# Cross-attention scores and logits of heads h and h+8 in two 64-row tiles of TensorE

## What was changed

Heads h and h+8 now stand in one stack slot: head h on partitions 0 to 56, head h+8 on partitions 64 to 120. Each stack holds 48 block rows, 6 mask rows and 3 maximum rows, and no zero rows. The score and logit matmuls of the two heads alternate between the two row tiles and write to the two PSUM banks. Each pair of heads waits once, for both readers of the pair before. Every read of a stack, every mask row and every move of maxima is issued once per row tile. The GpSimd fill with zeros goes, and the VectorE fill with ones covers the whole k stack. The order of heads, the columns of the row maxima and the picking matrices follow; three entries of the step table move.

```diff
@@ -49,11 +49,14 @@
 BLOCKS = len(Q_PART)
 ROWS1 = BLOCKS * HD
 MASK_ROW = BLOCKS * XD
-ROWS2 = 96
+ROWS2 = MASK_ROW + BLOCKS
 ROWS2M = ROWS2 + 3
+ROW_TILE = 64
+SLOTS = XH // 2
 
 
 HEAD_GROUPS = [[0, 2, 4, 6], [1, 3, 5, 7], [8, 10, 12, 14], [9, 11, 13, 15]]
+SLOT_OF = [0, 2, 1, 3, 4, 6, 5, 7]
 W_CHUNKS = 12
 W_COLS = 512
 HALF_FROM = 7
...
@@ -93,14 +96,14 @@
-    "V_PAD 0":   [-9.66, 8.22, 25.52, 43.59],
+    "V_PAD 0":   [-12.62, 8.22, 25.52, 43.59],
-    "V_PAD 1":   [-12.62, 14.01, 31.74, 47.69],
+    "V_PAD 1":   [-9.66, 14.01, 31.74, 47.69],
...
@@ -121,7 +124,7 @@
-    "DOWN 2":    [33.34, 50.16, 69.2, 79.53],
+    "DOWN 2":    [33.34, 50.16, 67.0, 79.53],
...
@@ -181,9 +184,18 @@
     return b + max(0, b - HALF_FROM) + half + 1
 
 
-def turned_heads(b, half):
+def turned_units(b, half):
 
     return (half * XH // 2, XH // 2) if b >= HALF_FROM else (0, XH)
+
+
+def max_col(b, u):
+
+    g, r = divmod(u, 2)
+    slot = SLOT_OF[g]
+    if b >= HALF_FROM:
+        return 16 * (slot // 4) + 8 * r + 2 * (slot % 4)
+    return 16 * r + 2 * slot
 
 
 def schedule(engine):
...
@@ -297,8 +309,8 @@
         ms1, rg = sb("ms1", [P, 2 * H]), sb("rg", [P, 2 * H])
         bn1, mv1, ve1, rstd1 = sb("bn1", [P, 2, 6]), sb("mv1", [P, 2, 2]), sb("ve1", [P, 2]), sb("rstd1", [P, 2])
         xv_s = sb("xv_s", [P, 512])
-        q_st = [sb(f"q_st{k}", [ROWS2M, XH, D], BF16) for k in range(2)]
-        k_st = [sb(f"k_st{k}", [ROWS2M, XH, D], BF16) for k in range(2)]
+        q_st = [sb(f"q_st{k}", [P, SLOTS, D], BF16) for k in range(2)]
+        k_st = [sb(f"k_st{k}", [P, SLOTS, D], BF16) for k in range(2)]
         v_pad = [sb(f"v_pad{k}", [P, 2, XH, 32]) for k in range(3)]
         row_max = [sb(f"row_max{k}", [P, 2 * XH]) for k in range(2)]
         max_r = sb("max_r", [2 * XH, P])
...
@@ -378,7 +390,7 @@
         dve_chain, pool_chain = sem("dve_chain"), sem("pool_chain")
 
         W_LOADS, LATE_LOADS = 3, 9
-        STACK_DMAS = 16 * (2 + 2 * len(RUNS))
+        STACK_DMAS = 16 * 2 * (2 + 2 * len(RUNS))
 
         def up_bank(n, f):
 
...
@@ -398,6 +410,15 @@
                     a = 3 - blocks if last_parts else 0
                     sp.dma_start(dst[first * dim:(first + blocks) * dim, heads, :],
                                  dram[a:a + blocks, :, heads, :].rearrange("a d h t -> (a d) h t")).then_inc(done, 16)
+
+            def stack_tiles(dst, dram, slots, last_parts, done):
+
+                for r in range(2):
+                    for first, blocks in RUNS:
+                        a = 3 - blocks if last_parts else 0
+                        row = ROW_TILE * r + first * XD
+                        sp.dma_start(dst[row:row + blocks * XD, slots, :],
+                                     dram[a:a + blocks, :, r, slots, :].rearrange("a d s t -> (a d) s t")).then_inc(done, 16)
 
             def load_w_attention():
                 sp.dma_start(wq_s[:, :, :], wq.rearrange("(c d) e -> d c e", c=DC)).then_inc(wq_in, 16)
...
@@ -523,30 +544,32 @@
                     sp.wait_ge(logit_mm, XH * (b - 2) + (half + 1) * (XH // 2))
                 if b == 0:
 
-                    sp.wait_ge(stacks_made, 6)
+                    sp.wait_ge(stacks_made, 2)
                     sp.wait_ge(mask_wr, 16 * 2 * len(RUNS))
-                heads = half_heads(half)
+                slots = half_slots(half)
                 for st, which in ((k_st[b % 2], 1), (q_st[b % 2], 0)):
-                    sp.dma_start(st[MASK_ROW:MASK_ROW + BLOCKS, heads, :],
-                                 mask_dram[which, :, b, :].unsqueeze(1).to_broadcast((BLOCKS, XH // 2, D))).then_inc(stacked[b % 2][half], 16)
+                    for r in range(2):
+                        row = ROW_TILE * r + MASK_ROW
+                        sp.dma_start(st[row:row + BLOCKS, slots, :],
+                                     mask_dram[which, :, b, :].unsqueeze(1).to_broadcast((BLOCKS, SLOTS // 2, D))).then_inc(stacked[b % 2][half], 16)
                 sp.wait_ge(xk_wr, 32 * (b // 2 + 1))
-                stack_rows(k_st[b % 2], xk_dram[b % 4], XD, heads, True, stacked[b % 2][half])
+                stack_tiles(k_st[b % 2], xk_dram[b % 4], slots, True, stacked[b % 2][half])
 
             def stack_q(b, half):
                 if b >= 2:
                     sp.wait_ge(logit_mm, XH * (b - 2) + (half + 1) * (XH // 2))
-                if b == 0:
-                    sp.wait_ge(stacks_made, 6)
                 sp.wait_ge(xq_wr, 32 * (b // 2 + 1))
-                stack_rows(q_st[b % 2], xq_dram[b % 4], XD, half_heads(half), False, stacked[b % 2][half])
+                stack_tiles(q_st[b % 2], xq_dram[b % 4], half_slots(half), False, stacked[b % 2][half])
 
             def maxT(b, half):
 
-                first, heads = turned_heads(b, half)
+                first, units = turned_units(b, half)
                 sp.wait_ge(max_split, turned(b, half))
-                for part in range(3):
-                    sp.dma_start(q_st[b % 2][ROWS2 + part:ROWS2 + part + 1, first:first + heads, :].rearrange("r h (c t) -> r (h c) t", c=2),
-                                 max_p[0:2 * heads, part, :]).then_inc(max_moved, 16)
+                for r in range(2):
+                    for part in range(3):
+                        row = ROW_TILE * r + ROWS2 + part
+                        sp.dma_start(q_st[b % 2][row:row + 1, first // 2:(first + units) // 2, :].rearrange("r s (c t) -> r (s c) t", c=2),
+                                     max_p[units * r:units * (r + 1), part, :]).then_inc(max_moved, 16)
 
             def store(n):
                 sp.wait_ge(out_made, 2 * (n + 1))
...
@@ -723,34 +746,38 @@
 
                 if g % 4 == 0:
                     pe.wait_ge(stacked[b % 2][g // 4], STACK_DMAS * (b // 2 + 1))
-                for k in range(2):
-                    h = 2 * g + k
-                    if XH * b + h >= 2:
-                        pe.wait_ge(max_made, XH * b + h - 1)
-                    for tc in range(2):
-                        last = mm(dots_ps[k][:, tc * D:(tc + 1) * D], q_st[b % 2][0:ROWS2, h, tc * P:(tc + 1) * P],
-                                  k_st[b % 2][0:ROWS2, h, :], start=True, stop=True)
-                    last.then_inc(dot_mm, 1)
+                if XH * b + 2 * g >= 2:
+
+                    pe.wait_ge(max_made, XH * b + 2 * g)
+                for tc in range(2):
+                    for r in range(2):
+                        rows = slice(ROW_TILE * r, ROW_TILE * r + ROWS2)
+                        last = mm(dots_ps[r][:, tc * D:(tc + 1) * D], q_st[b % 2][rows, SLOT_OF[g], tc * P:(tc + 1) * P],
+                                  k_st[b % 2][rows, SLOT_OF[g], :], start=True, stop=True)
+                        if tc:
+                            last.then_inc(dot_mm, 1)
 
             def maxT(b, half):
 
-                first, heads = turned_heads(b, half)
+                first, units = turned_units(b, half)
                 if b == 0:
                     pe.wait_ge(ident_made, 1)
-                pe.wait_ge(max_made, XH * b + first + heads)
+                pe.wait_ge(max_made, XH * b + first + units)
                 bank_free(WORK_BANK["MAXT"])
-                mm(work("MAXT")[0:2 * heads, 0:P], row_max[b % 2][:, 2 * first:2 * (first + heads)], ident[:, :], start=True, stop=True).then_inc(maxT_mm, 1)
+                mm(work("MAXT")[0:2 * units, 0:P], row_max[b % 2][:, 2 * first:2 * (first + units)], ident[:, :], start=True, stop=True).then_inc(maxT_mm, 1)
                 read_out[WORK_BANK["MAXT"]] = (max_split, turned(b, half))
 
-            def logits(c, u):
-
-                h = HEAD_GROUPS[u // 4][u % 4]
-                if XH * c + u >= 2:
-                    pe.wait_ge(exp_made, XH * c + u - 1)
+            def logits(c, g):
+
+                if XH * c + 2 * g >= 2:
+                    pe.wait_ge(exp_made, XH * c + 2 * g)
                 for half in range(2):
-                    last = mm(logit_ps[u % 2][:, half * D:(half + 1) * D], k_st[c % 2][0:ROWS2M, h, half * P:(half + 1) * P],
-                              q_st[c % 2][0:ROWS2M, h, :], start=True, stop=True)
-                last.then_inc(logit_mm, 1)
+                    for r in range(2):
+                        rows = slice(ROW_TILE * r, ROW_TILE * r + ROWS2M)
+                        last = mm(logit_ps[r][:, half * D:(half + 1) * D], k_st[c % 2][rows, SLOT_OF[g], half * P:(half + 1) * P],
+                                  q_st[c % 2][rows, SLOT_OF[g], :], start=True, stop=True)
+                        if half:
+                            last.then_inc(logit_mm, 1)
 
             def av(c, q):
 
...
@@ -761,20 +788,22 @@
                     else:
                         pe.wait_ge(av_copied, c)
                 pe.wait_ge(exp_made, XH * c + 4 * (q + 1))
+                o, odd = divmod(q, 2)
                 for half in range(2):
-                    for j, h in enumerate(HEAD_GROUPS[q]):
-                        o = (h // 8) * D
```

(44 more changed lines are left out.)

## The program it belongs to

```python
q = jnp.einsum('oc,bct->bot', Wq, target) + bq[None, :, None]
k = jnp.einsum('oc,bcs->bos', Wk, source) + bk[None, :, None]
v = jnp.einsum('oc,bcs->bos', Wv, source) + bv[None, :, None]
...
dot = jnp.einsum('bhdt,bhds->bhts', q, k) / math.sqrt(HEAD_DIM)
mask = target_mask[:, :, :, None] * source_mask[:, :, None, :]
dot = mask * dot - (1.0 - mask) * NEG
amap = jax.nn.softmax(dot, axis=-1) * mask
out = jnp.einsum('bhts,bhds->bhdt', amap, v)
```

## Where the time went without the edit

| | before |
|---|---|
| time, median of 3 executions | 392.54 us (389.83, 392.54, 394.48) |
| span of the profiled execution | 391.4 us |
| TensorE matmul (PE) busy | 294.3 us, 75% |
| TensorE weight load (PEld) busy | 203.4 us, 52% |
| VectorE (DVE) busy | 262.3 us, 67% |
| ScalarE (ACT) busy | 142.5 us, 36% |
| GpSimd (POOL) busy | 188.7 us, 48% |
| mean granted TensorE clock | 0.829 of full speed |
| DMA queue on SyncE, share of 16 engines | 31.0% |

### Profiler output for the unedited kernel

The page is one execution under the profiler, slowest core; times in us unless marked ns, Lnnn a source line. Parts: engine busy times, 40 slices in busy tenths (PEclk is TensorE's granted clock), DMA queues, the critical chain, the costliest instruction groups (busy, mean ns, idle before and its releaser), DMA issues.

```text
span 391.4 us, 6285 instructions
## 1 busy us (share of the span) xinstructions
PE 294.3 (75%) x2206; PEld 203.4 (52%) x2206; DVE 262.3 (67%) x512; ACT 142.5 (36%) x281; POOL 188.7 (48%) x219
## 2 busy tenths in 40 slices
PE   3766867585472679997778989886989789994673
PEld 2553443353321446564455858454857447763673
DVE  5683237859794796686568577777686977635372
ACT  4310121233132054434123553531663536681160
POOL 8668544599742237882017848016352021552051
PEclk9986595578665589999598999996999989998595
DMA  7592493240259500469211303310301220000000
GB/s 224 148 197 82 98 219 77 72 117 27 67 144 183 143 2 24 130 160 179 75 25 30 88 2 76 87 48 28 87 5 46 59 62 3 3 2 28 0 0 27
DMA packets 29614, 30.06 MB, mean 77 GB/s; under 512 B 5144, under 2 KB 25744, under 8 KB 28816
## 3 DMA queue, kind: packets, MB, share of 16 engines
q1 hardware_dynamic: 29584, 29.68, 31.0%
HBM read 22.08 MB, written 7.39 MB: 75 GB/s over the span
## 4 chain that ended last, share of the span: by engine, by line
PE 50%; DVE 25%; DMA 8%; issue 6%; ACT 4%; POOL 3%; SPq 2%; POOLq 0%; DVEq 0%; ACTq 0%
PE work_ps L822 8%; PE av_ps L767 6%; PE dots_ps L731 5%; DVE row_max L1149 5%; PE logit_ps L751 5%; PE work_ps L792 4%; PE sum_ps L844 3%; DVE sT L1074 3%; PE work_ps L641 3%; PE sum_ps L654 2%; DMA k_st<-xk_dram 2%; DMA k_st<-k_dram 2%; DMA q_st<-xq_dram 2%; DVE rden L1165 2%; PE work_ps L691 2%
## 5 line engine op out<-in xcount | busy, mean ns | idle before, releaser
L1149 DVE TENSOR_REDUCE row_max<-dots_ps 128x2 f32<-128x512 f32 x128 | 81.6, 681 | 19.3 <-PE dots_ps L731 18.7
L936 ACT ACTIVATE e_all<-logit_ps 128x512 f32<-128x512 f32 x128 | 69.4, 595 | 62.8 <-PE logit_ps L751 62.7
L731 PE MATMUL dots_ps<-k_st,q_st 96*128 96x256 bf16 x256 | 45.9, 298 | 12.3 <-DVE row_max L1149 6.8
L751 PE MATMUL logit_ps<-q_st,k_st 99*128 99x256 bf16 x256 | 41.8, 286 | 0.6 <-ACT e_all L936 0.2
L731 PEld LDWEIGHTS dots_ps<-k_st,q_st 96*128 96x128 bf16 x256 | 21.7, 104 | 33.8 <-DVE row_max L1149 17.3
L767 PE MATMUL av_ps<-e_all,v_pad 128*32 128x256 f32 x512 | 36.5, 406 | 2.0 <-ACT e_all L936 1.9
L1388 POOL TENSOR_TENSOR hl<-hid,hh 128x512 fp32r<-128x512 f32 x14 | 17.9, 1280 | 38.3 <-ACT hh L973 36.2
L822 PE MATMUL work_ps<-x2h,wgu_s 128*128 128x256 f32 x112 | 33.1, 324 | 2.7 <-ACT x2h L948 1.5
L1074 DVE TENSOR_TENSOR sT<-work_ps,decay 128x512 f32<-128x512 f32 x32 | 20.6, 685 | 20.9 <-PE sum_ps L654 11.6
L822 PE MATMUL work_ps<-x2l,wgu_s 128*128 128x256 f32 x112 | 31.1, 306 | 0.0
L1369 POOL TENSOR_TENSOR x_s<-y_s,mask_b 128x256 f32<-128x256 f32 x8 | 5.8, 725 | 52.4 <-DVE y_s L1168 52.3
(11 more groups left out here) (186 smaller groups left out, 625.6 us busy)
## 6 DMA issues: line engine op xcount, KB each, us to landing
hid<-in_wguT SPq DMA_DIRECT2D x8, 256.0 KB, 4.2
q_dram<-q_parts SPq DMA_DIRECT2D x8, 192.0 KB, 2.5
k_dram<-k_parts SPq DMA_DIRECT2D x8, 192.0 KB, 2.3
q_st<-q_dram SPq DMA_DIRECT2D x4, 384.0 KB, 4.6
k_st<-k_dram SPq DMA_DIRECT2D x4, 384.0 KB, 7.5
xk_dram<-xk_parts SPq DMA_DIRECT2D x8, 192.0 KB, 8.0
k_st<-xk_dram SPq DMA_DIRECT2D x16, 96.0 KB
xq_dram<-xq_parts SPq DMA_DIRECT2D x8, 192.0 KB, 2.4
```

The lines of the kernel that those rows point to most:

```text
L731: last = mm(dots_ps[k][:, tc * D:(tc + 1) * D], q_st[b % 2][0:ROWS2, h, tc * P:(tc + 1) * P], k_st[b % 2][0:ROWS2, h, :], start=True, stop ...
L751: last = mm(logit_ps[u % 2][:, half * D:(half + 1) * D], k_st[c % 2][0:ROWS2M, h, half * P:(half + 1) * P], q_st[c % 2][0:ROWS2M, h, :], s ...
L936: fn(e_s[u % 8].rearrange("p s t -> p (s t)"), logit_ps[u % 2][:, :], ACT.Exp, scale=DOT_SCALE).then_inc(exp_made, 1)
L1149: v.tensor_reduce(row_max[b % 2][:, 2 * h:2 * h + 2], dots_ps[k][:, :].rearrange("p (a s) -> p a s", a=2), AX.X, ALU.max).then_inc(max_mad ...
```

## A guess before measuring

No single engine was taken to bound the kernel; the chain of waits alternates between TensorE and VectorE. The sum was 392.5 - 13 (matmuls) + 4 (transfers) + 2 (joint wait) = 385.5 us, with a range of 376 to 398 us.

## On the chip

Change in run time: +4.3%.

The change made the kernel slower: 410.64 us (408.19 to 418.59, 4 executions) against 393.31 us (4 executions), a ratio of 1.0434 with a 95% interval of 1.0343 to 1.0526. In a second session it took 411.51 us against 392.49 us, a ratio of 1.0538 (1.0441 to 1.0636). The profiled execution of the changed kernel in the first session, 418.59 us, ran in a slower state of the chip: in this document medians count such executions, ratios and mean clocks leave them out, and the rows of after are those of the second session.

A forecast was written before the change was run, and what follows sets the result against it.

The forecast's parts named there:

- Two row tiles overlap: Score and logit matmuls: four matmuls in two row tiles should need about 0.40 us, against 0.61 and 0.60 us.
- The chain stands 13 us less on these matmuls: Score and logit matmuls, about 39 us of the chain of waits: a third comes off, 13 us less.
- Doubled transfers cost 4 us: Stack and maximum transfers double: maxima about 1 us later per batch, a stack of six another 1 us; 4 us in all.
- The joint wait costs 2 us: A pair of heads waits for both reductions of the pair before and not for one; charged 2 us.
- The lower clock is left to the range: A less busy TensorE may be granted a lower clock; no us charged in the sum.
- The strongest slower case, 404 us: Doubled issues, 1 us for maxima and 2 us for stacks per each of eight batches, land on the chain; tiles overlap little.

## Review

### Why the prediction was wrong

The kernel was forecast at 385.5 us, 7 us faster than before, and took 410.6 us, 17 us more. The main cause is the doubled number of DMA issues on SyncE's queue: doubled alone, with TensorE's work untouched, they made the kernel before 12.7 us slower, and the prediction had charged 4 us for them. The second error is that the 13 us saved on the matmuls never showed as time.

**Two row tiles overlap: right.** The forecast was 0.40 us for four matmuls; the trace has 0.38 to 0.39 us, and the two groups fell from 87.7 to 57.2 us busy.

**The chain stands 13 us less on these matmuls, and the kernel is 13 us faster by it: the first half right, the second wrong.** The two lines held 38.8 us of the chain before and 25.8 us after. But a kernel with row tiles and the old number of transfers (the mask rows and maxima of the second tile left out) took 398.6 us, 1.1% more than before: its two lines also held 25.9 us of the chain, and row maxima on VectorE and gaps between instructions had taken the place. Two things were set against the gain. First the pairing of the heads, below. Second, the granted clock: in one session the kernel before with only the transfers doubled ran at 0.830 and the change at 0.791, and with the same tile matmuls issued twice the change ran at 0.831. So less matmul work brought the lower clock, of the two levels (1.2 and 2.4 GHz) more time at the lower. The Trainium skill, "TensorE: Matmul & The Clock Gate", section "What's actually happening", says that the default is the throttled clock and "activity releases the throttle"; these clocks agree. The matmuls that the change left alone, counted group by group, were busy 297.1 us against 286.9, so 10.2 of the 30.5 us saved came back there; another 12 us were time in which other matmuls ran as well, and PE's whole busy time fell by only 8.5 us.

How many us the clock took is not measured. An estimate: over the 19 executions of the kernel before in the last session, the time falls by 2.0 us for each 0.01 of clock, which would make 5 us of the 0.024 that the row tiles with few transfers stood lower (0.813 against 0.837). The saved time was not worthless either: issuing the tile matmuls twice cost 7 to 10 us. The two things do not account for all of it. With the old number of transfers and no pairing, the two groups were 22.1 us shorter than before, the other groups as long as before (285.9 against 286.9 us), the clock 0.822 against 0.833, and the kernel took 393.5 us, level with before. The moved steps (2 us in a run of their own) and the clock (2 us by the estimate) can be a part of what held it there; the rest is open.

**Doubled transfers cost 4 us: the largest error.** The size was wrong by more than a factor of three. Cutting every transfer of stacks, mask rows and maxima in two in the kernel before, and nothing else, took it from 392.5 to 405.2 us, a ratio of 1.0355 (1.0289 to 1.0421): 12.7 us by the medians, 13.9 us by the ratio. This is the main cause of the slowdown of 17 to 19 us by the medians. The prediction counted 1 us per batch for the maxima and 1 us for the stack reads where the chain already stood on them. Its price for three moves of maxima, 1.04 us, was that of three stack reads; three moves of maxima take 1.78 us, and the mask rows, 32 issues more, were not counted. Above all, the queue of SyncE is one line: 155 more issues, of about 0.3 us each for stacks and masks and 0.59 us for maxima, are 96 x 0.32 + 32 x 0.30 + 27 x 0.59 = 56 us of more issuing. An issue that nobody waits for still delays the next one. In the changed kernel the maxima took 3.67 us of issue instead of 1.78, and came behind 2.57 us of stack reads instead of 1.06; the logits' idle time rose from 0.6 to 12.7 us. Bandwidth was not the matter: the bytes are the same (30.06 and 30.08 MB), the queue's share of the DMA engines is 28.9% against 31.0%, and with the transfers doubled in the kernel before the chain stood on the same two stack transfers for 6.27 and 6.26 us, less than the 9.01 and 7.99 of before.

**The joint wait costs 2 us: too small, and only in part the right mechanism.** The prediction charged a pair of heads for waiting for both reductions of the pair before. Pairing the heads in the kernel before, wait and order of the matmuls, took 397.4 us, a ratio of 1.0123 (1.0056 to 1.0190), 3.9 us by the medians and 4.8 us by the ratio. Taking the pairing out of the row-tile kernel with few transfers brought 5.1 us (398.6 to 393.5 us). The wait instruction is not the point: with a wait for each bank but the alternating order kept, the change took 409.4 us instead of 411.5, within the noise. So it is the order. With first halves of both heads before second halves of both, the first PSUM bank of scores is finished only just before the second, where before the two came one after the other. That VectorE therefore starts later, and TensorE then finds both banks taken, is read from the waits of the kernel before in pairs: VectorE waited 27.6 us for scores instead of 18.7, and the score matmuls 15.1 us for VectorE instead of 6.8.

**The lower clock is left to the range: it was named but not priced**, and it belonged in the sum, since the saving was all in TensorE's activity.

**The strongest slower case, 404 us, came nearest**: it named the doubled issues, and the time was 410.6 us. But it put them at 3 us for each of eight batches, 24 us, together with tiles that overlap little, and these two do not give 404: 392.5 + 24 is 416.5 with nothing saved, and 403.5 with the whole 13 us saved. The tiles did overlap well.

**The sum of the parts.** In the kernel before, the doubled transfers cost 3.55%, the pairing 1.23% and the three moved entries of the step table 0.51%, together 5.3%, or 20.8 us of 393. The change measured 4.3% and 5.4% in two sessions. So for the shorter matmuls themselves 0 to 4 us are left, with an uncertainty of about as much, and the parts need not add up exactly. That the doubled transfers are the main cause, and the pairing a second one, is shown; that the clock took part of the tiles' gain is argued from the clocks and the busy times, and no run held the clock still.

### What to carry to other kernels

Before a layout is split into two tiles, count what the split does to the number of DMA issues on the one queue that sends them, and add up the whole queue, not only the issues that someone waits for now. Price an issue by the same kind of transfer. Two matmuls that overlap also finish together: where two banks are handed to a reader in turn, compare the time saved on the matmuls with the time lost by handing both over at once. What a line holds of the chain is not what the kernel gains when the line gets shorter: here 13 us went from two lines of it, and with the old number of transfers the kernel gained nothing. And where the granted clock falls with TensorE's work, as here, a saving on TensorE is worth less than its length.

### What the runs showed of the hardware

The length of an issue on SyncE did not fall when a transfer was halved: the reads of the k stack, of 8 heads before and of 4 heads after, took 0.312 us each in either kernel (medians), the moves of maxima 0.590 us before and 0.589 us cut in two. Where the chain stood on a move of maxima in the changed kernel, it landed 1.79 to 1.80 us after its issue. The Trainium skill, "DMA: Bandwidth & Descriptors", section "Anatomy of one DMA — SWDGE (gpsimd) path", puts the fixed cost of a transfer at about 2 us for another way of issuing; these landings are of that size.

Moving three issues per batch to ScalarE's queue made the kernel 12 us slower, 423.3 against 411.5 us, although ScalarE is busy for only 35% of the span. Doubling the tile matmuls raised the granted clock from 0.791 to 0.831 and still cost 7 to 10 us.
